# Embedding gathers ahead of, instead of behind, an accumulating transfer in GpSimd's order

## The diff under test

GpSimd issues a chunk's gathers before the transfer of group E, not after it. Nothing else moves: the next chunk's transfer of A, and in front of chunk 8 the wait for the gathers and the index copy, still come behind both.

```diff
                 rest_by_pool(c, Z)
                 rest_by_pool(c, Y)
-                rest_by_dma(c, E)
                 if now and (g < MOVE_AT or later):
                     before = sum(SHARES[MOVE_AT:g]) if g >= MOVE_AT else FIRST_SHARE + sum(SHARES[:g])
                     for f in range(before, before + SHARES[g]):
                         gather(f)
+                rest_by_dma(c, E)
```

## The program it belongs to

```python
def cin_layer(h, h0, W, b):                       # W: (128, Hn * 32)
    Wr = W.reshape(128, h.shape[1], 32)
    x = einsum('bhd,bmd,ohm->bod', h, h0, Wr) + b[None, :, None]
    return relu(x)

e  = stack([tbl_f[ids[:, f]] for f in range(32)], axis=1)   # (1024, 32, 64)
x1 = cin_layer(e, e, W1, b1)
x2 = cin_layer(x1[:, :64], e, W2, b2)
z  = sum(concatenate([x1[:, 64:], x2], axis=1), axis=-1)    # (1024, 192)
h  = relu(concatenate([z, dense_ctx], axis=1) @ W_top1 + b_top1)
h  = relu(h @ W_top2 + b_top2)
y  = h @ W_top3
```

## The kernel as it stood

| | before |
|---|---|
| time, median of 3 (lowest to highest) | 2230.63 us (2230.32 to 2237.49) |
| the profiled execution: its time, its span | 2231.9 us, 2230.1 us |
| PE busy | 2121.2 us, 95% |
| POOL busy | 1882.7 us, 84% |
| DVE busy | 1868.9 us, 84% |
| ACT busy | 1639.9 us, 74% |
| chain that ended last | PE 81%, POOL 7%, DMA 6% |
| `minus<-sums` (A and E), issue to landing | 6.1 us median, 256 transfers |
| gathers into `land` (L294) | 224, mean 1027 ns on POOL |

### Its profile

How to read it: one execution, slowest core, us unless ns; L and a number is a source line. 1 busy time by engine, 2 the same in 40 slices (tenths; PEclk the granted TensorE clock), 3 DMA queues, 4 the chain that set the end, 5 groups by cost and what they waited for, 6 DMA issues and landing times.

```text
span 2230.1 us, 25461 instructions
## 1 busy us (share of the span) xinstructions
PE 2121.2 (95%) x8428; PEld 1446.2 (65%) x8428; DVE 1868.9 (84%) x1954; ACT 1639.9 (74%) x1944; POOL 1882.7 (84%) x1068
## 2 busy tenths in 40 slices
PE   0899999999999999999999999999999989999998
PEld 0566666666666666766676666666666766767675
DVE  1787889878898789997898788997889978998981
ACT  1776778768787687767787687776887767877773
POOL 7897999979989799988999799987999868777772
PEclk9999999999999999999999999999999999999999
DMA  3776877778777787777777778776877768776762
GB/s 83 174 166 165 190 180 170 165 168 191 177 170 167 169 191 173 167 165 185 182 170 166 170 179 183 167 169 165 186 179 169 170 164 185 172 168 161 168 158 43
DMA packets 135844, 372.89 MB, mean 167 GB/s; under 512 B 26977, under 2 KB 27617, under 8 KB 134690
## 3 DMA queue, kind: packets, MB, share of 16 engines
q0 software_dynamic: 49664, 226.53, 50.9%
q1 hardware_dynamic: 86050, 144.75, 20.9%
HBM read 11.51 MB, written 0.00 MB: 5 GB/s over the span
## 4 chain that ended last, share of the span: by engine, by line
PE 81%; POOL 7%; DMA 6%; issue 2%; ACT 1%; SPq 1%; DVE 1%; POOLq 0%; ACTq 0%; DVEq 0%
PE acc L422 19%; PE acc L429 18%; PE acc L423 18%; PE misc L413 17%; POOL low L319 5%; PE ybank L408 5%; DMA land<-in_tbl,idxs 2%; DMA emb<-land 2%; DMA xr<-xr 2%; POOL emb L294 1%; PE misc L483 1%; PE misc L464 1%; PE ybank L388 1%; DVE raw L652 1%; SPq L265 1%
## 5 line engine op out<-in xcount | busy, mean ns | idle before, releaser
L319 POOL TENSOR_TENSOR low<-raw,high 128x1024 fp32r<-128x1024 f32 (+1 forms) x512 | 1411.6, 2904 | 57.1 <-ACT high L570 43.8
L652 DVE TENSOR_TENSOR raw<-ybank,xr 128x1024 f32<-128x1024 f32 (+1 forms) x512 | 681.3, 1352 | 45.4 <-DMA xr<-xr 35.8
L422 PE MATMUL acc<-high,w2h 128*128 128x512 f32 x1280 | 594.6, 465 | 36.5 <-ACT high L570 36.5
L570 ACT CAST high<-raw 128x1024 fp32r<-128x1024 f32 (+1 forms) x512 | 566.2, 1149 | 13.8 <-DVE raw L652 10.4
L423 PE MATMUL acc<-high,w2l 128*128 128x512 f32 x1280 | 508.1, 397 | 0.0
L413 PE MATMUL misc<-whole,w1t 128*128 128x512 f32 x1024 | 484.1, 595 | 0.2 <-DVE whole L662 0.2
L652 DVE TENSOR_TENSOR sums<-ybank,xr 128x1536 f32<-128x1536 f32 x256 | 447.8, 1749 | 17.4 <-DMA minus<-sums 16.8
L429 PE MATMUL acc<-low,w2h 128*128 128x512 f32 x1280 | 452.7, 435 | 0.0
L568 ACT ACTIVATE minus<-sums 128x1536 fp32r<-128x1536 f32 x256 | 381.6, 1491 | 4.8 <-DVE sums L652 1.7
L575 ACT ACTIVATE xr<-misc 64x512 f32<-64x512 f32 x256 | 151.6, 592 | 307.4 <-PE misc L413 304.3
L313 POOL DMA_DIRECT2D minus<-sums x256 | 249.2, 974 | 145.7 <-PE acc L423 124.9
(11 more groups left out here) (78 smaller groups left out, 1871.5 us busy)
## 6 DMA issues: line engine op xcount, KB each, us to landing
minus<-sums POOLq DMA_DIRECT2D x256, 768.0 KB, 6.1
yrot<-ysame SPq DMA_DIRECT2D x128, 224.0 KB, 2.5
xr<-xr SPq DMA_DIRECT2D x128, 224.0 KB, 2.4
xr<-xr SPq DMA_DIRECT2D x128, 192.0 KB, 2.5
xr<-xr SPq DMA_DIRECT2D x128, 160.0 KB, 2.4
emb<-neg POOLq DMA_DIRECT2D x32, 512.0 KB, 5.5
xr<-xr SPq DMA_DIRECT2D x128, 96.0 KB, 2.4
xr<-xr SPq DMA_DIRECT2D x128, 64.0 KB, 2.4
```

Source lines behind the costliest of these rows:

```text
L319: nc.gpsimd.tensor_tensor(rest_of(k), product_of(k), round_of(k).bitcast(F32), ALU.subtract)\
L422: nc.tensor.matmul(psum, weights[:, w, :], round_of(k)[:, i, :], start=first and i == 0, stop=False)
L570: nc.scalar.copy(round_of(k), product_of(k)).then_inc(s_round[k], 1)
L652: nc.vector.tensor_tensor(product_of(k), y, x, ALU.mult).then_inc(s_product[k], 1)
```

## Expected

PE, busy 95% of the span, was taken to bound the steady stretch; 2230.6 us, less 23 for the earlier last gather, plus 10 for VectorE's waits, gave about 2217 us, range 2195 to 2252.

## Measured

The edit cost 2.4% of the run time.

With the gathers ahead of group E's transfer the kernel takes 2287.5 us (2285.3 to 2289.55) against 2232.9 us before (medians of four runs each): ratio 1.0242, 95% interval 1.0219 to 1.0265. The instructions of PE, VectorE and ScalarE are the same in number and order; only GpSimd's order differs.

The account below looks back on a forecast made before the run.

Parts of the forecast that it names:

- The gain from the last gather: At the tile boundary, the last gather issued ahead of E lands 3 to 3.5 us earlier; 21 to 25 us saved over seven tiles.
- VectorE's wait: Before the E product, VectorE waits about 1.8 us in some 105 chunks, mostly absorbed; charged 0.1 us a chunk, about 10 us.
- the 0.9 us of room: In a steady chunk, VectorE's next E product would come 7.0 us after E's issue; landing takes 6.1, leaving 0.9.
- The strongest way to the other side: VectorE's 1.8 us wait in every chunk reaches PE at 0.5 us, 52 against 23 saved: about 2260 us; slower 0.28.
- the gain of 23 us: At the tile boundaries, the saving from the earlier last gather, estimated at 21 to 25 us and entered as 23.

## Afterwards

### Why the prediction was wrong

The main cause of the loss is this: two or three gathers ahead of E make its transfer 2.4 us later or more in most chunks, VectorE may not write its next E product before that transfer has landed, and the delay goes around a loop that ends at PE. VectorE's wait for such transfers rose from 16.8 us (16 times) to 128.7 us (84 times, all but one for E's). With a second buffer for E's products, which removes that wait, the changed kernel took 2251.0 us instead of 2287.5; the same buffer in the old order gave 2231.4. With the gathers also put back behind E in chunks 8 to 15, it took 2225.5 us.

**The gain from the last gather: the gather sized right, the copy behind it not.** The forecast said that the last gather of a tile sits behind E's transfer in the queue, that ahead of it the gather would land 3 to 3.5 us earlier, and that this is 21 to 25 us over seven tiles. The gather did land that much earlier: from the end of GpSimd's last subtractions to the start of the copy of the landed rows it was 6.2 us before and 2.7 us after. The step that failed is that all of this is saved. The forecast moved the copy forward and kept its duration; the copy, which now ran beside E's transfer as well as A's, took 7.90 us instead of 4.99 (medians of seven 6.8 and 4.6), and ScalarE's wait for it fell by 1.6 us a tile. With only that gather ahead of E the kernel took 2222.7 us against 2233.5: 10.8 us, half of what was forecast.

**VectorE's wait: roughly sized, and then wrongly dismissed.** The forecast saw that two gathers delay E by more than the 0.9 us of room that VectorE had, and reckoned with waits of 1.8 us in some 105 chunks; they were 1.5 us in 84. The step that failed is the next one, that "most of this should vanish in VectorE's own idle time", charged at 0.1 us a chunk. Its only ground was one chunk of before in which E landed late, 8.1 us after its issue, VectorE waited 1.10 us, and the period did not grow. What decides is the loop: PE frees a buffer, GpSimd subtracts two groups, issues the gathers and E, E lands, VectorE forms the E product and z, PE goes on through the next chunk and frees the buffer again. With two gathers in it, it took 33.1 us, against the 32.1 us that PE needs for the two chunks it spans, and PE's waits for z rose from 1.2 us (once) to 35.7 us (34 times). The second buffer for E's products takes the transfer out of the loop: those waits were gone, and the kernel was 36.5 us faster. With one gather ahead, VectorE still waited 58.3 us in 80 chunks, but PE only 4.4 us for z, and the kernel took 2229.9 us: that loop is about 31.7 us and fits. Gathers ahead of E in all the chunks but the one with the last gather cost 64.8 us (2287.5 less the 2222.7 with the last gather alone), 0.7 us in each of 97 chunks, not 0.1; the wait for E is the larger part of that, 36.5 us, and 25.5 us hang on the place of the gathers in chunks 8 to 15, told below.

**The strongest way to the other side was the one that came.** The forecast named it, a wait in every chunk that reaches PE, at 0.5 us a chunk and 2260 us. Its direction was right; its sum was 27 us too low, about half of that because it kept the gain of 23 us, where 10.8 came, and half because it put the cost at 52 us, where 64.8 came, not all of it by that wait.

**What the forecast did not see: a later E makes A later too.** Before, the gathers stood between the two large transfers on GpSimd's queue, and in a chunk with three of them E was issued 5.1 us ahead of A; after, 0.6 us. Counted from E's issue, A landed about as late in both orders (medians 10.6 us before, 10.0 after), so the head start that E loses to the gathers is added to A's own time to landing: its median went from 6.1 to 7.9 us, and to 9.5 us where three gathers go ahead. In chunks 8 to 15 this costs: with two buffers for E alone, VectorE waited for A's transfer and PE for both, for A's more; in one such chunk A took 10.24 us to land. Two buffers for both groups' products did not help (2249.0 us against 2251.0), since PE waits for that rest itself and VectorE then waited longer for the rotations of x (68.7 us instead of 40.4). Putting the gathers back between E and A in those chunks did, 25.5 us. Left ahead of E in chunks 0 to 7, they still made A land 8.0 us after its issue, and that cost next to nothing; why the second half of a tile has less room was not measured.

### What to carry to other kernels

Before something is moved ahead of a transfer, follow the loop that the transfer closes, from the engine that frees its buffer back to that engine, count the chunks that it spans, and compare it with the time that the busiest engine needs for as many. Here a loop of 31.7 us beside 32.1 cost about 7 us in all, and one of 33.1 us cost 36.5 us by that wait alone, however well one late case was absorbed. A large transfer that starts later can also make the one behind it land later. Where only one of many moved instructions is on the path, move that one: here the last gather of a tile alone was worth 10.8 us, and all of them cost 54.6.

### What was not expected of the hardware

The copy of 1 MB from `land` to `emb` took 4.99 us beside one 768 KB transfer (A's) and 7.90 us beside two (E's and A's), so that a start 3.5 us sooner brought it home only 1.6 us a tile sooner, by ScalarE's wait. And where two 768 KB accumulating transfers were issued 0.6 us apart (chunks 13 and 15 of the changed kernel) the second landed after 9.5 us, by the median, against 5.9 us in the same chunks of before, where they were 5.1 us apart.
